# Attention stage with its engine orders rearranged and its causal mask made of 64-row products

## The chip, the cores and the metric

The kernel runs on one core of a Trainium2 chip. The metric is the device time of one execution in microseconds (us). TensorE (PE in the rows; PEld is its weight loads), VectorE (DVE), ScalarE (ACT) and GpSimd (POOL) compute, SyncE (SP) issues DMAs. Each engine works through its own list in order; semaphores order the engines among themselves.

## The reference, cut to what matters

A patch embedding gives 16 sequences of 250 tokens with 256 channels. One causal attention layer (16 heads of 16) and one mixture of 8 experts, top 2, follow.

```
h = tok(x)                                    # 16 x 250 x 256
h = h + attn(layernorm(h))                    # scores -inf above the diagonal, softmax
x2 = layernorm(h); probs = softmax(x2 @ router_w + router_b)
h = h + sum over the top 2 experts of prob * (gelu(x2 @ w1[e] + b1[e]) @ w2[e] + b2[e])
```

## The kernel before, in words

Three stages run one after the other: `tokenizer`, `attention`, `experts`. Each ends in a barrier of all engines. The change touches `attention` alone, which has a setup block and a main block.

**Setup block.** SP loads the attention weights, GpSimd builds constants, among them the masks `mask_q` and `mask_k` (125 rows, 2 x 126 columns, bf16: 0 where a key may be seen, -1e30 elsewhere). The block ends when every engine is through its list.

**Main block.** One sequence is a batch b (16 of them, 250 rows as 2 x 125). The 16 heads are four groups d = 0 to 3, n = 4b + d; q = 0, 1 is one half (two heads) of a group. `body(b, ...)` writes the order of one batch out for each engine; batches 5 to 14 run as a hardware loop, batch 15 (`LAST`) has a body of its own with less work, and a tail of single steps follows. For a group, TensorE does, in this order:

- `scores(n+2, q=0)`: scores of the group two ahead, for its row maxima (`maxima`, `rows_of_max` on VectorE); bank pair BSC
- `scores_t(n, q=0)`: transposed scores of this group with the maxima folded in; bank pair BST; it waits for the exponentials (`exps`, ScalarE) of the half before, which read BST
- `project(n+3)`: queries and keys three groups ahead into BQ and BK; `round_qk` (ScalarE) and `split_qk` (VectorE) split them into a high and a low part
- then work that only one d has: `turn(pay)` at d = 1, `turn_o(1)` at d = 2, `values_of` at d = 0
- `values(n-1)`: probabilities times values into BO_; `copy_o` (ScalarE) moves the result into `os`
- `ranks` at d = 3; `scores(n+2, q=1)`; `turn_o(0)` at d = 1, `turn(on)` at d = 2
- `turn_max(n+1)`: the maxima turned into BQ, when `split_qk` has read it; `augment` (ScalarE) puts them into `qs`
- `compress` at d = 0; `scores_t(n, q=1)`; `out_proj` at d = 2; `turn(xn)` at d = 3

Both kinds of scores go through `masked`. It first writes the mask into each of two banks as a product of the 125 x 125 identity with the mask, and then accumulates the scores: each head pair sits in the partition halves 0-63 and 64-127, and each of the four score products contracts over 64 rows.

```
for a in range(2):
    both = ps[0:TT, bank + a, 0:2 * S].rearrange(...)[:, :, 0:HALF]
    pe.matmul(both, identb[0:TT, 0:TT], mask[:, :, :], start=True, ...)
```

The steps of one batch trail: batch b-1 is normalised, turned and projected (`turn_o`, `norm_o`, `turn(on)`, `out_proj`, `add_res`) and batch b-2 is routed (`ln2`, `turn(pay)`, `route_logits`, `logits`, `choose`, `gates`, `ranks`, `place`) inside the body of b. GpSimd makes the factors of both layer norms (`factors`) and scatters the routed rows (`scatter`: four indirect DMAs). Before the change its order in a batch is scatter, `factors` of `ln2`, `factors` of `ln1`. `p` holds two groups of four heads; `os` has four slots, one for each d, and at d = 2 `copy_o` of group 0 waits until `turn_o(1)` has read the slot. `round_w`/`split_w` convert the expert weights on the side, one part in each group.

**Tail.** After the last group, batches 14 and 15 are finished one after the other, `pads` (nine DMAs of 272 KB) close the row regions when the final counts are known (`pads_ready`), and VectorE builds the table of tiles for `experts`.

## Time and profile before

| what | us |
|---|---|
| three runs: lowest, median, highest | 1143.06, 1144.1, 1144.33 |
| profiled execution: its time | 1141.4 |
| its span, first to last instruction | 1139.4 |
| busy: TensorE, VectorE, ScalarE, GpSimd | 995.7, 673.1, 539.4, 256.8 |

The span starts at 0. The setup block of the attention stage lies at 94 to 106 us, its main block at 106 to 681, the experts after it. A timeline row gives start, length, engine, line, operation, output and inputs, form and count; in square brackets the idle time of the engine just before and what ended it.

### The profile page before, as it was taken

The numbers are of one execution on the slowest core, as the hardware profiler recorded it, in microseconds if no ns is written. First come the engines' busy times: TensorE is split into PE (matmuls) and PEld (weight loads), VectorE is DVE, ScalarE is ACT, GpSimd is POOL, SyncE is SP. The second block draws the span as 40 slices with busy tenths as digits, with TensorE's granted clock in tenths as the row PEclk, the third lists the DMA queues.
The fourth block names the chain that finished last, engine by engine and source line by source line (L and its number), as shares of the span: only waits on it lengthen the run. The fifth ranks groups of instructions, "written<-read, shape, count | busy, mean of one in ns | idle before, by whom it ended". The sixth has DMA issues, their size and how long they took to land. (4 is left out here: it accounts for less than half of the span.)

```text
span 1139.4 us, 27023 instructions
## 1 busy us (share of the span) xinstructions
PE 995.7 (87%) x8478; PEld 816.5 (72%) x8479; DVE 673.1 (59%) x1802; ACT 539.4 (47%) x1057; POOL 256.8 (23%) x286
## 2 busy tenths in 40 slices
PE   3992699999999999998998519999999999999991
PEld 3881566777777777776776317898998989989981
DVE  3112457878888888886875334555555555555550
ACT  1221367777777777775775213333332333323330
POOL 0002000022222222211222321232332333323322
PEclk9996589999999999998997758999999999999996
DMA  3222011122222222221222242232322323323225
GB/s 41 62 62 80 19 38 48 59 72 85 84 84 82 76 83 76 72 78 49 78 72 75 59 131 83 47 57 38 57 51 44 57 38 57 52 43 57 40 36 162
DMA packets 79168, 73.61 MB, mean 65 GB/s; under 512 B 26780, under 2 KB 70614, under 8 KB 78934
## 3 DMA queue, kind: packets, MB, share of 16 engines
q1 hardware_dynamic: 50806, 52.91, 16.7%
q0 software_dynamic: 19424, 19.01, 9.8%
q10 hardware_dynamic: 8896, 1.15, 0.7%
q8 instruction: 25, 0.41, 0.2%
q14 instruction: 17, 0.14, 0.0%
HBM read 43.08 MB, written 33.98 MB: 68 GB/s over the span
## 5 line engine op out<-in xcount | busy, mean ns | idle before, releaser
L1439 ACT ACTIVATE hg<-ps,b1s 128x256 f32<-128x256 f32 x312 | 122.5, 475 | 277.0 <-PE ps L1581 277.0
L1581 PE MATMUL ps<-xs,ws 128*128 128x256 bf16 x1872 | 212.2, 274 | 0.0
L1596 PE MATMUL ps<-ws,hs 128*128 x1872 | 210.6, 273 | 0.0
L1581 PEld LDWEIGHTS ps<-xs,ws 128*128 x1872 | 183.9, 98 | 22.2 <-issue 0.2
L1596 PEld LDWEIGHTS ps<-ws,hs 128*128 128x128 bf16 x1872 | 183.2, 98 | 20.8
L788 POOL DMA_INDIRECT rows<-pay,slot x64 | 82.1, 1283 | 254.4 <-DVE slot L958 221.4
L1542 POOL DMA_INDIRECT acc<-yt,target x78 | 127.8, 1638 | 48.6 <-issue 48.6
L632 ACT ACTIVATE p<-ps 125x752 f32<-125x752 f32 x128 | 101.9, 796 | 33.0 <-PE ps L1122 31.6
L1483 DVE CAST hs<-hg 128x1024 bf16<-128x1024 f32 x78 | 54.2, 695 | 82.6 <-ACT hg L1439 82.6
L1485 DVE TENSOR_TENSOR hs<-hg,hs 128x1024 bf16<-128x1024 f32 x78 | 95.6, 1226 | 2.7
L648 ACT ACTIVATE qs<-ps 2x500 fp32r<-2x500 f32 x128 | 74.2, 580 | 46.2 <-PE ps L1154 44.9
L846 DVE TENSOR_REDUCE mx<-ps 125x2 f32<-125x500 f32 x128 | 85.5, 668 | 0.0
L1107 PE MATMUL ps<-cs,wuh 128*128 128x250 f32 x256 | 73.4, 317 | 0.2 <-ACT qs L648 0.2
L776 POOL TENSOR_TENSOR rstd<-var_e,minus_half 125x2 f32<-125x2 f32 x33 | 24.5, 744 | 200.8 <-DVE var_e L879 200.2
L1109 PE MATMUL ps<-cs,wul 128*128 128x250 f32 x256 | 66.5, 291 | 0.0
L1538 POOL TENSOR_TENSOR target<-toki,zero 128x2 int32<-128x2 int32 x39 | 7.4, 190 | 257.5 <-DVE yt L1499 255.0
L824 DVE TENSOR_TENSOR ws<-wraw,ws 128x512 f32 (+1 forms) x64 | 44.5, 695 | 35.0 <-ACT ws L628 33.5
L1122 PE MATMUL ps<-ks,qs 64*125 64x126 f32 (+1 forms) x512 | 65.1, 334 | 0.0
L845 DVE TENSOR_REDUCE mx<-ps 125x2 f32<-125x252 f32 x128 | 53.2, 415 | 15.9 <-PE ps L1122 15.3
L1117 PE MATMUL ps<-mask_k,identb 125*125 125x252 bf16 x256 | 52.2, 286 | 10.0 <-ACT p L632 10.0
L294 PE MATMUL ps<-wot,hid 128*125 128x256 f32 x256 | 59.8, 379 | 1.2 <-ACT hid L253 1.2
L819 DVE SCALAR_TENSOR_TENSOR qs<-q_r,ccol,ps 128x500 fp32r<-128x500 f32 x64 | 46.6, 728 | 23.2 <-ACT q_r L637 23.2
(201 smaller groups left out, 1597.5 us busy)
## 6 DMA issues: line engine op xcount, KB each, us to landing
wraw<-in_L_ffn_w SPq DMA_DIRECT2D x128, 128.0 KB
tile_in<-rows SPq DMA_DIRECT2D x39, 272.0 KB, 3.0
h_ln<-acc SPq DMA_DIRECT2D x17, 250.0 KB
acc<-hout SPq DMA_DIRECT2D x16, 250.0 KB
h_new<-acc SPq DMA_DIRECT2D x16, 250.0 KB
acc<-h_new SPq DMA_DIRECT2D x16, 250.0 KB
out<-acc SPq DMA_DIRECT2D x1, 4000.0 KB, 14.3
rows<-p SPq DMA_DIRECT2D x5, 272.0 KB, 5.6
```

Source lines behind the costliest of these rows:

```text
L632: act.activation(p[:, g % 2, 2 * q:2 * q + 2, :], ps[0:TT, BST:BST + 2, 0:BS], ACT.Exp, scale=SCALE).then_inc(exp_done, 1)
L648: cp = act.activation(qs[row, g, :, :].rearrange("p a n -> p (a n)"), ps[row, BQ, 0:2 * S], ACT.Copy)
L788: pool.indirect_dma_start(out=rows[:, :], out_offset=bass.IndirectOffsetOnAxis(ap=slot[:, t, c:c + 1], axis=0), in_=pay[u][:, t, :], in_of ...
L846: dve.tensor_reduce(mx[:, 1, 2 * q:2 * q + 2], ps[0:TT, BSC:BSC + 2, HALF:BS], AX.X, ALU.max).then_inc(max_read, 1)
L1107: pe.matmul(o, wuh[k][:, w, :, :, :].rearrange("p a r d -> p (a r d)"), cs[:, k, :], start=True, stop=False)
L1109: mm = pe.matmul(o, wul[k][:, w, :, :, :].rearrange("p a r d -> p (a r d)"), cs[:, k, :], start=False, stop=True)
L1122: mm = pe.matmul(ps[0:TT, bank + a, cols], lhs, rhs, start=False, stop=True, skip_group_check=True)
L1439: ins = act.activation(hg[u][:, j, :], hidden(j), ACT.Gelu, bias=b1s[:, bass.ds(e, 1), j])
L1485: dve.tensor_tensor(hs[u][:, a:b, 1, :], hg[u][:, a:b, :], hs[u][:, a:b, 0, :], ALU.subtract).then_inc(h_split, 1)
L1542: pool.indirect_dma_start(out=acc[:, :], out_offset=bass.IndirectOffsetOnAxis(ap=target[:, t:t + 1], axis=0), in_=yt[u][:, t, :], in_offse ...
L1581: mm = pe.matmul(hidden(j), w, xs[u][:, c, xp, :], start=n == 0, stop=n == 3 * DC - 1)
L1596: mm = pe.matmul(ps[:, BY + u, t * D:(t + 1) * D], hs[u][:, j, hp, t * 128:(t + 1) * 128], w, start=j == 0 and hp == 0 and wp == 0, stop=j ...
```

## The change

It has two parts. **The mask:** `masked` writes it with four products instead of two. Each contracts over 64 rows and stands in the partition half of its head: for c = 0, 1 a unit matrix `unit` (64 x 125) times a mask piece `mask` (64 rows, 124 or 128 columns). The pieces are made by GpSimd in partitions 0-63 and copied to 64-127 by six DMAs at the end of SP's list in the setup block. **The orders:** `p` has three half groups instead of two groups; `os` has a fifth slot, and `copy_o(n-1)` stands in every group with no wait for `turn_o`; GpSimd makes the `ln2` factors ahead of the scatter; the tail is rearranged over other banks, `turn_o(1)` and the turns of the tail write banks of their own, `out_proj` of batch 15 stands ahead of `ranks` of batch 14, `add_res` of batch 15 stands ahead of the placing of batch 14, and the pads' constants are prepared ahead of the last routing.

```
-        mask_q = sb("mask_q", [TT, 2, HALF], BF16)
-        mask_k = sb("mask_k", [TT, 2, HALF], BF16)
+        halves = {"q": (HALF // 2 + 1, 63), "k": (HALF // 2 - 1, 62)}
+        unit = {n: sb(f"unit_{n}", [128, 2, TT], BF16) for n in halves}
+        mask = {n: [sb(f"mask_{n}{c}", [128, 2, w], BF16) for c, w in enumerate((cut, HALF - cut))]
+                for n, (cut, _) in halves.items()}
...
-        p_all = sb("p", [128, 2, 4, BS], F32)
+        p_all = sb("p", [128, 3, 2, BS], F32)
...
+        def half(g, q):
+            return g % 2 if q == 0 else 2
...
-        os_ = sb("os", [128, NG, S], F32)
+        os_ = sb("os", [128, NG + 1, S], F32)
+
+        def os_of(g, u):
+            return os_[:, NG if g == 0 and u else g, :]
...
+        late_x2t = [os_[:, 2 * u:2 * u + 2, :] for u in range(2)]
...
@@ setup, SP
                 load_res(sp, 0)
+                sp.wait_ge(masks_made, 1)
+                for m in (*unit.values(), *mask["q"], *mask["k"]):
+                    sp.dma_start(m[LOW:128, :, :], m[0:LOW, :, :]).then_inc(masks_copied, 16)
                 sp.wait_ge(ccol_in, 64)
+                sp.wait_ge(masks_copied, 16 * 6)
...
@@ setup, GpSimd
+                for n, (_, rows_) in halves.items():
+                    for c, (lo, hi) in enumerate(((0, rows_), (rows_, TT))):
+                        pool.affine_select(out=unit[n][0:LOW, c, lo:hi], in_=unit[n][0:LOW, c, lo:hi],
...
@@ main, SP
-                sp.wait_ge(pads_ready, 1)
+                sp.wait_ge(pad_laid, 1)
                 sp.dma_start(rows[SPARE:SPARE + ROWS, :].rearrange("(p t) w -> p t w", p=128),
                              padding).then_inc(padded, 16)
+                sp.wait_ge(pads_ready, 1)
                 pad(sp, range(0, E, 2))
...
@@ main, ScalarE
-                    act.activation(p[:, g % 2, 2 * q:2 * q + 2, :], ps[0:TT, BST:BST + 2, 0:BS],
+                    act.activation(p[:, half(g, q), :, :], ps[0:TT, BST:BST + 2, 0:BS],
...
-                        if d == 2:
-                            if back1:
-
-                                act.wait_ge(turn_o_ps, 2 * b)
-                            copy_o(n - 2, 0)
                         if d == 1 and back2:
                             copy_turned(x2_ps, b - 2, x2t, x2_turned)
-                        if d == 0 and back1 or d > 1:
-                            copy_o(n - 1, (d - 1) % NG)
+                        if back1 or d > 0:
+                            copy_o(n - 1, (d - 1) % NG, u)
...
-                        round_w(b, d)
+                        if not (last and d == 3):
+                            round_w(b, d)
...
-                copy_o(NG * B - 1, NG - 1)
+                copy_o(NG * B - 1, NG - 1, LAST % 2)
+                round_w(LAST, NG - 1)
                 ln2(LAST - 1, (LAST - 1) % 2)
-                copy_turned(x2_ps, LAST - 1, x2t, x2_turned)
-                copy_turned(turn_n_ps, LAST, ont, on_turned)
+                copy_turned(x2_ps, LAST - 1, late_x2t[0], x2_turned, BST)
+                copy_turned(turn_n_ps, LAST, ont, on_turned, BK)
...
@@ main, GpSimd
                 with pool.Fori(1, (LAST - 1) // 2) as k:
                     for u in range(2):
-                        factors(2 * k + 2 + u, 0, ln1_var, ln1_ready)
+                        factors(2 * k - 1 + u, 1, ln2_var, ln2_ready)
                         scatter(k, u)
-                        factors(2 * k - 1 + u, 1, ln2_var, ln2_ready)
-                factors(LAST + 1, 0, ln1_var, ln1_ready)
+                        factors(2 * k + 3 + u, 0, ln1_var, ln1_ready)
                 for b in (LAST - 2, LAST - 1, LAST):
+                    if b == LAST:
+                        lay_base()
+                    factors(b, 1, ln2_var, ln2_ready)
                     scatter((b + 1) // 2, (b - 1) % 2)
-                    factors(b, 1, ln2_var, ln2_ready)
...
@@ main, VectorE, tail
                 norm_o(LAST, 0)
-                norm_o(LAST, 1)
+                norm_o(LAST, 1, BQ)
+                split_w(LAST, NG - 1)
                 logits(LAST - 1)
                 choose(LAST - 1)
+                add_res(LAST, False)
+                ln2_stats()
                 gates(LAST - 1, (LAST - 1) % 2)
                 take_ranks(LAST - 1)
                 place(LAST - 1, (LAST - 1) % 2)
-                add_res(LAST, False)
-                ln2_stats()
...
@@ main, TensorE
-                def masked(bank, mask, lower, upper):
-
-                    for a in range(2):
-                        both = ps[0:TT, bank + a, 0:2 * S].rearrange("p (k n) -> p k n", k=2)[:, :, 0:HALF]
-                        pe.matmul(both, identb[0:TT, 0:TT], mask[:, :, :], start=True, stop=False,
-                                  skip_group_check=True)
+                def masked(bank, name, lower, upper):
+
+                    cut = halves[name][0]
+                    for c, (lo, hi) in enumerate(((0, cut), (cut, HALF))):
+                        for a in range(2):
+                            rr = slice(a * LOW, (a + 1) * LOW)
+                            both = ps[0:TT, bank + a, 0:2 * S].rearrange("p (k n) -> p k n", k=2)[:, :, lo:hi]
+                            pe.matmul(both, unit[name][rr, c, :], mask[name][c][rr, :, :], start=c == 0, stop=False,
+                                      skip_group_check=True)
...
@@ main, TensorE, tail
-                turn_o(0)
-                pe.wait_ge(o_normed, 2 * B - 1)
-                turn_o(1)
+                turn_o(0, LAST % 2)
+                turn_o(1, LAST % 2, BQ)
                 pe.wait_ge(x2_ready, LAST)
+                turn(pay[(LAST - 1) % 2], x2_ps, BST)
                 pe.wait_ge(o_normed, 2 * B)
-                turn(pay[(LAST - 1) % 2], x2_ps)
+                turn(on, turn_n_ps, BK)
                 pe.wait_ge(x2_turned, LAST)
-                pe.wait_ge(rank_read, LAST - 1)
-                route_logits()
-                turn(on, turn_n_ps)
+                route_logits(late_x2t[0])
+                pe.wait_ge(on_turned, B)
+                out_proj()
                 pe.wait_ge(hot_ready, LAST)
                 ranks()
-                pe.wait_ge(on_turned, B)
-                out_proj()
```

## Rows read from the trace of the kernel before

**Rows 1.** Busy time by stretch of 30 us: PE, PEld, DVE, ACT, POOL, granted clock.

```profile
440.00:470.00 30.00, 28.59 (x256) 21.54 (x254) 24.21 (x79) 22.41 (x41) 7.14 (x8) 1.00 0.25 75
```

**Rows 2.** Timeline of TensorE: two masked products, and two plain products of 256 columns.

```profile
449.34 0.38 PE L1117 MATMUL ps<-mask_k,identb 125*125 125x252 bf16 x2
449.65 0.44 PE L1122 MATMUL ps<-qs,ks 64*125 64x250 f32 x4
450.01 0.43 PE L1117 MATMUL ps<-mask_q,identb 125*125 125x252 bf16 x2
...
475.71 0.28 PE L1162 MATMUL ps<-wvh,cs 128*125 128x256 f32 x1
475.83 0.28 PE L1163 MATMUL ps<-wvl,cs 128*125 128x256 f32 x1
```

**Rows 3.** Timeline of one batch of the loop, all engines: the places where engines hand over.

```profile
462.87 0.42 DVE L867 TENSOR_TENSOR xn<-ps,rden 125x256 f32<-125x256 f32 x1
...
470.14 0.73 DVE L819 SCALAR_TENSOR_TENSOR qs<-q_r,ccol,ps 128x500 fp32r<-128x500 f32 x1
...
471.15 0.65 PE L1154 MATMUL ps<-ident,mxt 125*128 125x125 f32 x4
...
473.97 0.40 PE L1117 MATMUL ps<-mask_k,identb 125*125 125x252 bf16 x2 [0.27 <-ACT p L632]
...
476.54 0.72 DVE L819 SCALAR_TENSOR_TENSOR qs<-q_r,ccol,ps 128x500 fp32r<-128x500 f32 x1
...
477.83 0.43 PE L1154 MATMUL ps<-ident,mxt 125*128 125x125 f32 x2
...
480.21 0.59 ACT L654 ACTIVATE q_r<-ps 128x500 fp32r<-128x500 f32 x1 [0.53 <-PE ps L1170]
...
482.47 1.09 ACT L679 ACTIVATE pay<-h_new,shift,rstd 125x256 f32<-125x256 f32 x2 [0.36 <-DMA rows<-pay,slot]
...
484.75 0.73 DVE L819 SCALAR_TENSOR_TENSOR qs<-q_r,ccol,ps 128x500 fp32r<-128x500 f32 x1 [0.85 <-ACT q_r L637]
...
493.54 0.42 DVE L867 TENSOR_TENSOR xn<-ps,rden 125x256 f32<-125x256 f32 x1
```

**Rows 4.** Timeline of GpSimd and TensorE around 514 us.

```profile
489.67 0.69 POOL L776 TENSOR_TENSOR rstd<-var_e,minus_half 125x2 f32<-125x2 f32 x1 [7.32 <-DVE var_e L879]
...
514.07 1.19 POOL L788 DMA_INDIRECT rows<-pay,slot  x1 [3.60 <-issue]
...
517.56 0.70 PEld L1178 LDWEIGHTS ps<-ident,pay 125*128 125x128 f32 x4 [3.44 <-ACT pay L679]
...
525.91 0.69 POOL L776 TENSOR_TENSOR rstd<-var_e,minus_half 125x2 f32<-125x2 f32 x1 [9.61 <-DVE var_e L879]
```

**Rows 5.** Timeline of TensorE in the last batch.

```profile
612.38 0.62 PE L1178 MATMUL ps<-ident,pay 125*128 125x125 f32 x4 [2.45 <-ACT pay L679]
```

**Rows 6.** Timeline of the tail, all engines.

```profile
634.60 0.69 DVE L824 TENSOR_TENSOR ws<-wraw,ws 128x512 bf16<-128x512 f32 x1 [1.97 <-ACT ws L628]
...
640.42 1.09 ACT L679 ACTIVATE pay<-h_new,shift,rstd 125x256 f32<-125x256 f32 x2 [5.59 <-POOL shift L779]
...
652.97 0.16 DVE L879 TENSOR_SCALAR var_e<-mv 125x2 f32<-125x2 f32 x1
...
656.98 1.09 ACT L679 ACTIVATE pay<-h_new,shift,rstd 125x256 f32<-125x256 f32 x2 [10.15 <-POOL shift L779]
...
666.46 0.37 SPq L617 DMA_DIRECT2D rows<-p  x1
```

**Rows 7.** Timeline at the end of the setup block.

```profile
104.83 0.37 SPq L459 DMA_DIRECT2D rb<-in_L_ffn_router_b  x1
105.24 0.34 SPq L441 DMA_DIRECT2D h_new<-acc  x1
106.13 0.75 DVE L873 BATCH_NORM_STATS2 st<-h_ln 125x6 f32<-125x256 f32 x2 [2.45 <-PEq L443]
```

**Rows 8.** DMA issues, 94 to 112 us: queue, count, KB each, us to landing.

```profile
p<-in_L_attn_W_uq SPq DMA_DIRECT2D x2, 64.0 KB, 2.2
```

More of the change, by code:

```diff
@@ L479, in _ @@
                     pool.memset(w[:, :, :, SPAREB, :].bitcast(F32), 0.0)
-                for m in (mask_q, mask_k, ones):
-                    pool.memset(m[:, :] if m is ones else m[:, :, :], 1.0 if m is ones else 0.0)
+                for m in (*unit.values(), *mask["q"], *mask["k"]):
+                    pool.memset(m[0:LOW, :, :], 0.0)
+                pool.memset(ones[:, :], 1.0)
                 pool.memset(below[:, :], 1.0)
@@ L491, in _ @@
                 pool.drain()
-                pool.affine_select(out=mask_q[:, :, :], in_=mask_q[:, :, :], compare_op=ALU.is_ge, fill=NEG, base=0,
-                                   pattern=[[1, 2], [-1, HALF]], channel_multiplier=1)
-                pool.affine_select(out=mask_k[:, :, :], in_=mask_k[:, :, :], compare_op=ALU.is_ge, fill=NEG, base=0,
-                                   pattern=[[-1, 2], [1, HALF]], channel_multiplier=-1)
+                for n, (_, rows_) in halves.items():
+                    for c, (lo, hi) in enumerate(((0, rows_), (rows_, TT))):
+                        pool.affine_select(out=unit[n][0:LOW, c, lo:hi], in_=unit[n][0:LOW, c, lo:hi],
+                                           compare_op=ALU.not_equal, fill=1.0, base=-1, pattern=[[-1, hi - lo]],
+                                           channel_multiplier=1)
+                for c in range(2):
+                    pool.affine_select(out=mask["q"][c][0:LOW, :, :], in_=mask["q"][c][0:LOW, :, :],
+                                       compare_op=ALU.is_ge, fill=NEG, base=-1 - c,
+                                       pattern=[[1, 2], [-1, mask["q"][c].shape[2]]], channel_multiplier=1)
+                    pool.affine_select(out=mask["k"][c][0:LOW, :, :], in_=mask["k"][c][0:LOW, :, :],
+                                       compare_op=ALU.is_ge, fill=NEG, base=1,
+                                       pattern=[[-1, 2], [1, mask["k"][c].shape[2]]], channel_multiplier=-1)
+                pool.drain()
+                pool.memset(unit["q"][0:1, 1, 0:halves["q"][1]], 1.0)
+                pool.memset(unit["k"][0:1, 0, halves["k"][1]:TT], 1.0)
+                pool.memset(mask["k"][0][0:1, :, :], NEG)
+                pool.drain()
+                pool.nop().then_inc(masks_made, 1)
                 pool.affine_select(out=below[:, :], in_=below[:, :], compare_op=ALU.is_gt, fill=0.0, base=0,
@@ L663, in copy_v, with copy_o, copy_turned @@
                              ).then_inc(v_ready, 1)
[L665 removed]
+                def copy_o(n, g, u):
                     act.wait_ge(pv_ps, n + 1)
[L667 to L669 removed]
+                    act.copy(os_of(g, u), ps[:, BO_, 0:S]).then_inc(o_read, 1)
+                def copy_turned(ready, b, dst, done, bank=BM):
                     act.wait_ge(ready, b + 1)
[L671 removed]
+                    act.copy(dst[:, :, :].rearrange("p c n -> p (c n)"), ps[:, bank, 0:2 * S]).then_inc(done, 1)
                 def exp_logits(b):
@@ L1015, in body @@
                             place(b - 2, u, before == 2)
-                        split_w(b, d)
+                        if not (last and d == 3):
+                            split_w(b, d)
                 for b in range(5):
@@ L1031, in _ @@
                 place(LAST - 1, (LAST - 1) % 2)
-                add_res(LAST, False)
-                ln2_stats()
-                logits(LAST)
-                choose(LAST)
-                gates(LAST, LAST % 2)
-                take_ranks(LAST)
-                place(LAST, LAST % 2)
-                def tt(o, a, b, op):
-                    dve.tensor_tensor(o, a, b, op)
-                    dve.drain()
-                dve.wait_ge(base_ready, 1)
+                dve.wait_ge(base_ready, 5)
                 dve.tensor_copy(part[:, :], part_i[:, :])
@@ L1050, in _, with tt @@
                 dve.drain()
-                dve.tensor_scalar(padding[:, :, D + E], part[:, :], float(NTOK), None, ALU.add)
-                dve.tensor_copy(starts[:, :], count[0:1, :])
-                dve.drain()
-                dve.nop().then_inc(pads_ready, 1)
+                dve.tensor_scalar(padding[:, :, D + E], part[:, :], float(NTOK), None, ALU.add).then_inc(pad_laid, 1)
+                logits(LAST, BSC + 1)
+                choose(LAST)
+                gates(LAST, LAST % 2)
+                take_ranks(LAST, BSC + 1)
+                dve.drain()
+                dve.tensor_copy(starts[:, :], count[0:1, :]).then_inc(pads_ready, 1)
+                place(LAST, LAST % 2)
+                def tt(o, a, b, op):
+                    dve.tensor_tensor(o, a, b, op)
+                    dve.drain()
                 tt(used[:, :], count[0:1, :], region0[0:1, :], ALU.subtract)
```

77 lines of the change are left out of this document (36 added, 41 removed).

## The prediction

> **What bounds the kernel now.** I read the busy time by stretch first, to see where in the attention stage the engines stand; then the waits, to see who hands over to whom; then the timeline of one batch, to follow the handovers round until they close; last the timelines of the odd places (the long step near 514 us, the last batch, the tail, the end of setup). The tokenizer and the experts are not touched, so the experts move as a whole with the end of the attention stage.
>
> In the loop TensorE is busy 28.6 us of 30, VectorE 24.2 and ScalarE 22.4 [rows 1]. That looks like a TensorE bound, but a busy TensorE in this trace includes the tails of products that overlap, and the reader should look at who waits for whom at each handover. Take the time at which VectorE normalises `on`: 462.87, and one batch later 493.54, so a batch is 30.67 us [rows 3]. In between one ring of work closes, and it has five legs:
>
> 1. 462.87 to 471.15, from `norm_o(1)` to `turn_max` of d = 3. TensorE shows no wait here. But a second path runs beside it, over ScalarE and VectorE (copy, `augment`, `exps`, `exp_logits`, `gates`, `split_w`, `maxima`, `add_res`, `split_qk`): its `split_qk` ends at 470.14 + 0.73 = 470.87, and `turn_max` may not overwrite BQ before it. TensorE comes only 0.28 us later.
> 2. 471.15 to 473.97: `augment` and `exps` on ScalarE; `scores_t` waits for them [0.27 us, rows 3].
> 3. 473.97 to 480.21: TensorE does `scores_t`, `project`, `values_of`, `values`, `scores`, `turn_max` (477.83), `compress`; ScalarE waits for it. Beside it VectorE's `split_qk` ends at 476.54 + 0.72 = 477.26 and allows `turn_max` from there.
> 4. 480.21 to 484.75: ScalarE rounds, takes `exps`, `round_w`, waits 0.36 us for `ln2`'s factors, does `ln2`, `exps`, `round_qk`; VectorE waits for it.
> 5. 484.75 to 493.54 + 0.42: VectorE back to back, from `split_qk` of d = 1 to `norm_o(1)`.
>
> So TensorE alone sets leg 3, and leg 1 by 0.28 us; the rest belongs to ScalarE and VectorE. Work taken off TensorE inside legs 2, 4 and 5 is hidden by them.
>
> **The mask's price.** Before, from the mask's start to the first score product takes 449.65 - 449.34 = 0.31 us, and the whole masked product 450.01 - 449.34 = 0.67 [rows 2]. Two plain products of 256 columns follow each other by 0.12 us [rows 2], so two masks of 252 columns stream in 0.24; the other 0.07 is the passage from 128-row to 64-row products. The two halves of a new pair stand in different rows of the array and write different banks, as the score products do, whose row shows four in 0.44 us. If they run side by side, the mask streams 128 + 124 columns, 0.12 us: at best 0.31 - 0.12 = 0.19 us less. At worst the two loads of weights more and the passage, which now lies ahead of the mask, eat it: the four score products, 376 columns, take 450.01 - 449.65 = 0.36, and at that rate 252 columns are 0.24, so 0.07 less; nothing in the trace excludes a loss, which is a rival below. I take 0.19, since `scores_t(n, 0)` comes directly behind other 64-row products and `scores(n+2, 1)` behind products of 17 columns that already stand in another shape.
>
> The Trainium skill, "TensorEngine Tiling (Array Packing)", section "Key Properties", says that changing the tiling mode drains TensorE. The trace agrees with its 0.07 us over the streaming. By that rule the drain is not removed but moved ahead of the mask wherever 128-row work precedes, and if it also held for the two products in leg 3, each would gain 0.12, and the sum below would come out about 2 us higher.
>
> **A batch, leg by leg.** Leg 1: four masked products lie on TensorE's path, 4 x 0.19 = 0.76, but `split_qk` allows 0.28 less a handover of about 0.08: 0.2 us. Leg 3: two masked products, 0.38 us; VectorE's bound there is 477.83 - 477.26 = 0.57 less the same handover, about 0.5, so it isn't reached: 0.4. Leg 4: GpSimd makes the factors of `ln2` ahead of the four scatters, so the wait of 0.36 goes. Together 0.95 us. Bounds: with 0.07 for a mask, 0.2 + 0.14 + 0.36 = 0.7; with VectorE's bound reached 1.05. The scatters do not vanish: 4 x 1.49 us (1.19 and 0.30 idle [rows 4]) now run beside leg 5, and may slow small VectorE instructions there; I put that at 0 to 0.36, what GpSimd being late costs in leg 4. What is late next after `ln2`: the factors of `ln1`, now behind the scatters; their use is two groups later, half of the 30.67 us, so this costs nothing. The new `copy_o` at d = 1 falls into a gap in which ScalarE waits for `turn_max`; without it, it would cost less than 0.59 us, the time of a copy of twice its columns at 480.21 [rows 3]. Taking away the wait of `values` for `copy_o` at d = 2 costs and gives nothing: it lies inside leg 5, and TensorE would stand at `turn(on)` for VectorE anyway; without that cover it would give about the time of such a copy, up to 0.59 us a batch. The third half group of `p` makes `exps(n, 1)` wait for `values(n-1)`, which `copy_o` just ahead of it waits for already. Fourteen batches: 14 x 0.95 = **-13.3 us** (-4 to -15).
>
> **The long step.** One batch takes 525.91 - 489.67 = 36.2 us instead of 30.67: the fourth scatter starts 3.60 us late, the factors of `ln2` stand behind it, ScalarE holds `exps` behind `ln2`, and TensorE waits 3.44 us for `pay` [rows 4]. With the factors ahead of the scatter the same delay falls on the `ln1` factors, which have half a batch. **-5.6 us** (0 if it comes back elsewhere).
>
> **The last batch.** TensorE waits 2.45 us for `pay` [rows 5], partly for the same reason; the factors come some 0.6 us sooner, and the wait for `copy_o` at d = 2, no longer covered by a full VectorE, goes too. **-1.5 us** (0 to -3, with both waits gone whole).
>
> **The tail.** `ln2` sums of batch 14 stand behind `split_w`, which waits 1.97 us and takes 0.69: 2.6 us go. Batch 15's sums are ready at 652.97 + 0.16 = 653.13, `ln2` starts at 656.98, 3.85 later, with a scatter between; power, shift and handovers need about 1.15 (0.69 for the power [rows 4]). So 2.7 us go, and as much for batch 14, whose `ln2` at 640.42 has a scatter ahead too [rows 6]. `out_proj` and `add_res` of batch 15 ahead of the ranking and placing of batch 14: about 2.5, an estimate from some fifteen VectorE steps of 0.16 each with their gaps. The counts are given out ahead of `place` and of the constants: about 1. The pads start at 666.46 [rows 6] and all that follows moves with them: 2.6 + 2 x 2.7 + 2.5 + 1 = 11.5, and I take **-11.3 us** (-7 to -13; the scatter of batch 15 comes behind the start of the pads and may end last).
>
> **Setup.** SP's list ends with a load at 105.24, and the barrier falls at 106.1 [rows 7]. Six copies follow now. Issues are 0.41 us apart there [rows 7], so 2.5 us, and the last must land: 2.2 us for 64 KB [rows 8]. No work covers this; GpSimd, whose list there is short, has the pieces made before SP gets to the copies; if not, it is a wait on top. **+5 us** (+4 to +6; a smaller copy can land sooner).
>
> **Sum.** -13.3 - 5.6 - 1.5 - 11.3 + 5 = -26.7 us. The profiled execution took 1141.4 us, so it would take 1114.7. The median of the runs is 1144.1, 2.7 above it, so the runs should come to **1117 us**. A change under 0.2%, 2.3 us, can hardly be told from none.
>
> **The rivals.**
>
> - *TensorE was the bound after all.* Then all 16 masked products of a batch count, 16 x 0.2 = 3.2 us, 45 a run: 1144.1 - 45 - 5.6 - 1.5 - 11.3 + 5 = 1086. For it: 28.6 of 30 busy. Against it: the three waits of legs 2, 4 and 5.
> - *The loop hardly moves.* The scatters beside leg 5 give back what leg 4 gains, and the mask gains 0.07: 14 x 0.3 = 4, so 1144.1 - 4 - 13.4 = 1127. For it: leg 5 is VectorE back to back. Against it: leg 3 is TensorE's.
> - *The long step stays*, at another wait: 1117 + 5.6 = 1123. For it: its cause, the 3.60 us, is not removed, and I don't know it. Against it: half a batch of slack.
> - *The small products cost more than they save* (slower). If the pairs don't run side by side and each load is seen, a masked product grows by x; per batch 16x against TensorE's 1.4 us free of 30. With x = 0.2: 14 x (3.2 - 1.4) = +25 and 1144.1 + 25 - 13.4 = 1156. It decides from 14 x (16x - 1.4) = 13.4, x = 0.15. Against it: the score products' pairs.
>
> **Chances.** Forecast 0.5 (its own range 1110 to 1121), TensorE bound 0.1, loop hardly moves 0.25, long step stays 0.1, slower 0.05. The range must leave out no more than 2 in 10: TensorE bound and slower outside leave 0.15; the tail's and last batch's bounds widen it to 1100 to 1131. Faster 0.92, within 0.2% 0.03, slower 0.05.
>
> **What would show it.** Mask rows of 128 and 124 columns that start in pairs; the step from a mask to its score near 0.12; a batch of 29.7 us by the `norm_o(1)` row; `scores_t` still waiting for `exps`; no wait above 3 us for `pay`; first attention sums at 111; pads at about 640. Wrong would be: pairs one after the other, or a batch under 29 us, which would mean that the ring was not the bound.

## The result and the profile after

The changed kernel takes **1116.06 us** (median of 4 runs, 1114.12 to 1117.45), the kernel before 1143.58 (median of 4 runs, the three above and one more beside the changed kernel). The ratio is **0.976 (95% interval 0.974 to 0.978)**. The profiled execution took 1114.12 us with a span of 1112.4, against 1141.4 and 1139.4.

To see where the 27.0 us of span went, I cut both profiled executions at events that each has once. *Setup* runs from GpSimd's first instruction after the tokenizer to VectorE's first sums in the main block; the *lead-in* from there to the first exponentials; the *loop* from these to the first exponentials of batch 15; *last and tail* from there to the first tile that the experts load. A *usual batch* is the median over ten batches of the distance of the same exponentials.

| us | setup | lead-in | loop | usual batch | longest batch | last and tail | experts |
|---|---|---|---|---|---|---|---|
| before | 11.34 | 33.50 | 463.72 | 30.68 | 36.48 | 78.58 | 457.46 |
| after | 18.02 | 32.21 | 444.05 | 29.94 | 30.03 | 65.56 | 457.84 |
| difference | +6.7 | -1.3 | -19.7 | -0.74 | | -13.0 | +0.4 |

The busy times of a stretch of the loop, with the columns of [rows 1] (the last three are the granted clock, the DMA share and GB/s):

```profile
440.00:470.00 30.00, 26.62 (x296) 20.75 (x295) 24.88 (x80) 23.00 (x44) 6.63 (x8) 1.00 0.27 80
```

TensorE lost 2 us of work in these 30 us, and the batch became 0.74 shorter: most of what TensorE saves is not on the path. The masks themselves, TensorE's timeline (start, length, line, output and inputs, form, count), against [rows 2]:

```profile
444.33 0.33 PE L1148 MATMUL ps<-mask_k,unit_k 64*125 64x124 bf16 x4
444.46 0.42 PE L1153 MATMUL ps<-qs,ks 64*125 64x250 f32 x4
444.72 0.28 PE L1148 MATMUL ps<-mask_q,unit_q 64*125 64x128 bf16 x4
444.80 0.47 PE L1153 MATMUL ps<-ks,qs 64*125 64x126 f32 x4
```

From the mask to its first score is 444.46 - 444.33 = 0.13 us instead of 0.31, and the next masked product starts after 0.39 instead of 0.67. The four mask products do run in two pairs side by side: the single starts within a pair lie under 0.01 us apart, the two pairs 0.05 to 0.11.

One batch at its handovers, all engines, against [rows 3]:

```profile
427.62 0.42 DVE L895 TENSOR_TENSOR xn<-ps,rden 125x256 f32<-125x256 f32 x1
...
434.88 0.72 DVE L847 SCALAR_TENSOR_TENSOR qs<-q_r,ccol,ps 128x500 fp32r<-128x500 f32 x1
...
435.66 0.65 PE L1185 MATMUL ps<-ident,mxt 125*128 125x125 f32 x4 [0.32 <-DVE qs L847]
...
438.48 0.29 PE L1148 MATMUL ps<-mask_k,unit_k 64*125 64x124 bf16 x3 [0.29 <-ACT p L662]
...
441.79 0.59 ACT L692 COPY v<-ps 125x512 f32<-125x512 f32 x1
...
442.44 1.96 PE L1201 MATMUL ps<-xnt,wd 128*128 128x250 f32 x8
...
444.44 0.59 ACT L684 ACTIVATE q_r<-ps 128x500 fp32r<-128x500 f32 x1 [0.69 <-PE ps L1201]
...
446.48 1.09 ACT L709 ACTIVATE pay<-h_new,shift,rstd 125x256 f32<-125x256 f32 x2 [0.25 <-POOL shift L806]
...
448.77 0.73 DVE L847 SCALAR_TENSOR_TENSOR qs<-q_r,ccol,ps 128x500 fp32r<-128x500 f32 x1 [0.75 <-ACT q_r L667]
...
457.55 0.42 DVE L895 TENSOR_TENSOR xn<-ps,rden 125x256 f32<-125x256 f32 x1
```

By the legs of the prediction: leg 1 is 8.04 us (8.28 before), and `turn_max` now shows that it waits for VectorE's `split_qk`. Leg 2 is 2.82, as before. Leg 3 is 5.96 (6.24): `compress` starts only when ScalarE's `copy_v` ends, at 441.79 + 0.59 = 442.38. Leg 4 is 4.33 (4.54): `ln2` waits 0.25 for GpSimd's shift instead of 0.36. (The row of `ln2` in [rows 3] names a scatter's DMA as what ended the 0.36; but the shift ends at 482.35 there, 0.12 ahead of `ln2`, and 0.11 ahead of it after the change, so it is the shift in both.) Leg 5 is 8.78 (8.79). Together 29.93.

GpSimd around the place of the long step [rows 4]: the fourth scatter is late as before, and what stands behind it now is the factors of `ln1`.

```profile
509.99 1.19 POOL L815 DMA_INDIRECT rows<-pay,slot  x1 [0.30 <-issue]
515.26 1.19 POOL L815 DMA_INDIRECT rows<-pay,slot  x1 [4.07 <-issue]
516.48 0.74 POOL L803 TENSOR_TENSOR rstd<-var_e,minus_half 125x2 f32<-125x2 f32 x1
```

The last batch [rows 5], where TensorE still waits for `pay`:

```profile
594.91 0.16 DVE L907 TENSOR_SCALAR var_e<-mv 125x2 f32<-125x2 f32 x1
...
596.52 1.09 ACT L709 ACTIVATE pay<-h_new,shift,rstd 125x256 f32<-125x256 f32 x2 [1.69 <-POOL shift L806]
...
597.75 1.07 PE L1209 MATMUL ps<-ident,pay 125*128 125x125 f32 x4 [2.73 <-ACT pay L709]
```

The tail [rows 6], VectorE's sums, `ln2` and SP's pads, the spare rows first (631.39) and then the others:

```profile
616.89 0.16 DVE L907 TENSOR_SCALAR var_e<-mv 125x2 f32<-125x2 f32 x1
618.18 1.09 ACT L709 ACTIVATE pay<-h_new,shift,rstd 125x256 f32<-125x256 f32 x2 [0.70 <-POOL shift L806]
...
628.48 0.16 DVE L907 TENSOR_SCALAR var_e<-mv 125x2 f32<-125x2 f32 x1
629.77 1.09 ACT L709 ACTIVATE pay<-h_new,shift,rstd 125x256 f32<-125x256 f32 x2 [5.86 <-POOL shift L806]
...
631.39 0.37 SPq L646 DMA_DIRECT2D rows<-p  x1
...
639.35 4.39 SPq L591 DMA_DIRECT2D rows<-p  x4
```

From the variances to `ln2` it is 1.29 us now for either batch, against 656.98 - 652.97 = 4.01 [rows 6].

The end of setup [rows 7]; below it the landing times of two copies (queue, count, KB, us from issue to landing):

```profile
105.52 0.51 SPq L476 DMA_DIRECT2D unit_q<-unit_q  x1
...
107.99 1.24 SPq L476 DMA_DIRECT2D mask_k<-mask_k  x2
112.70 0.75 DVE L901 BATCH_NORM_STATS2 st<-h_ln 125x6 f32<-125x256 f32 x2 [9.01 <-PEq L455]
```

```profile
mask_k<-mask_k SPq DMA_DIRECT2D x1, 15.5 KB, 3.6
mask_k<-mask_k SPq DMA_DIRECT2D x1, 16.0 KB, 3.6
```

Two issues take 1.24 us, so the last begins near 108.6; it lands 3.6 us later, near 112.2, and VectorE's first sums behind the barrier follow at 112.70.

### The profile page after: what moved, and what is told of

It reads as the page before. It is cut to its first block and busy times, and to the rows that moved or that the text cites. A ratio compares the mean times of both kernels' runs of the same rounds, so it can differ in the third digit from the quotient of the medians.

```text
span 1112.4 us, 28051 instructions
## 1 busy us (share of the span) xinstructions
PE 944.4 (85%) x8990; PEld 792.3 (71%) x8991; DVE 672.4 (60%) x1802; ACT 537.8 (48%) x1057; POOL 256.7 (23%) x299
## 5 line engine op out<-in xcount | busy, mean ns | idle before, releaser
L815 POOL DMA_INDIRECT rows<-pay,slot x64 | 78.0, 1219 | 33.8 <-issue 27.9
L1209 PE MATMUL ps<-ident,xn 125*128 125x125 f32 x132 | 23.0, 301 | 49.4 <-ACT xn L709 27.1
L1153 PE MATMUL ps<-ks,qs 64*125 64x126 f32 (+1 forms) x512 | 62.1, 321 | 0.0
L1148 PE MATMUL ps<-mask_k,unit_k 64*125 64x124 bf16 (+1 forms) x512 | 41.4, 237 | 20.6 <-ACT p L662 20.6
```

The costliest lines, as they stand in the source:

```text
L815: pool.indirect_dma_start(out=rows[:, :], out_offset=bass.IndirectOffsetOnAxis(ap=slot[:, t, c:c + 1], axis=0), in_=pay[u][:, t, :], in_of ...
L1153: mm = pe.matmul(ps[0:TT, bank + a, cols], lhs, rhs, start=False, stop=True, skip_group_check=True)
```

## The experiments

Twelve kernels. Their table comes first; the ratio is to the runs of the kernel before on the same chip, and the stretches are those above. The longest batch may be the first.

| us | median | ratio (95%) | setup | lead-in | loop | usual batch | longest | last and tail |
|---|---|---|---|---|---|---|---|---|
| old mask | 1115.09 | 0.977 (0.975-0.980) | 11.35 | 33.44 | 450.61 | 30.39 | 30.47 | 65.55 |
| mask alone | 1143.66 | 1.000 (0.998-1.002) | 18.22 | 32.25 | 463.83 | 30.72 | 37.59 | 76.66 |
| factors alone | 1134.47 | 0.993 (0.990-0.995) | 11.34 | 33.57 | 455.87 | 30.41 | 31.60 | 78.23 |
| scatter first | 1128.08 | 0.988 (0.985-0.991) | 18.09 | 32.12 | 459.37 | 30.71 | 37.46 | 67.10 |
| four slots | 1118.53 | 0.979 (0.975-0.982) | 17.96 | 32.22 | 448.11 | 29.95 | 31.45 | 66.18 |
| tail: scatter first | 1129.87 | 0.990 (0.986-0.993) | 18.01 | 32.08 | 444.02 | 29.94 | 30.02 | 79.31 |
| tail: place first | 1118.95 | 0.979 (0.976-0.983) | 18.47 | 31.72 | 443.01 | 29.95 | 30.96 | 66.78 |
| tail: both | 1127.46 | 0.988 (0.986-0.990) | 18.36 | 32.26 | 445.41 | 29.95 | 31.07 | 76.61 |
| copies later | 1108.86 | 0.972 (0.969-0.975) | 11.34 | 32.57 | 445.10 | 29.96 | 31.09 | 65.98 |
| values first | 1116.58 | 0.977 (0.974-0.980) | 18.27 | 32.12 | 443.79 | 29.95 | 31.07 | 66.05 |
| sums first | 1112.55 | 0.975 (0.973-0.977) | 18.14 | 32.11 | 442.12 | 29.66 | 30.76 | 64.99 |
| three steps | 1105.96 | 0.967 (0.964-0.971) | 11.36 | 32.27 | 440.76 | 29.52 | 30.66 | 65.05 |

The stretches repeat to some 0.1 us in setup and in the usual batch. The tokenizer ahead of them ends between 94.6 and 98.5 us in these executions, with nothing of it edited, which is a good part of the spread of the runs. In some executions one to three batches are about 1.1 us longer (30.7 to 31.1); the cause is open. The first batch varies too: with nothing of it edited it takes 28.40 us in the changed kernel and 26.27 in the kernel called place first below. So a difference of two loops that comes from one execution each is good to some 2 us, and the usual batch says more.

**Old mask.** The new orders, with the mask as it was: two products over 125 rows, and no pieces and copies in setup. The core of the edit:

```
-                            pe.matmul(both, unit[name][rr, c, :], mask[name][c][rr, :, :], start=c == 0, stop=False,
-                                      skip_group_check=True)
+                        pe.matmul(both, identb[0:TT, 0:TT], mask[:, :, :], start=True, stop=False,
+                                  skip_group_check=True)
```

> The new orders with the old mask (two products over 125 rows, no copies in setup). If the loop is a ring in which TensorE sets only legs 1 and 3, two masked products of 0.28 us more each lengthen leg 3 by 0.28 (0.56 less about 0.26 that lies behind copy_v already) and leg 1 by 0.24: 14 x 0.52 = 7.3 us more in the loop, 6.6 less in setup, so 1117 us, within 3 us of the changed kernel. If TensorE were the bound, 16 masked products a batch at 0.28 would count: 14 x 4.5 = 63 more, 6.6 less, 1172 us. If the mask gained nothing at all in the loop, 1109.5.

Measured 1115.09. The loop is 6.6 us longer than with the new mask (8.3 without the first batch, which is 1.7 shorter here), setup 6.7 shorter: in this change the mask earns about what its copies cost, and nearly the whole gain comes with the orders, within the 2 us or so that the loops vary. TensorE is not the bound; 16 masked products a batch would have cost 63 us.

**Scatter first.** One step put back, in GpSimd's loop.

```
-                        factors(2 * k - 1 + u, 1, ln2_var, ln2_ready)
                         scatter(k, u)
+                        factors(2 * k - 1 + u, 1, ln2_var, ln2_ready)
```

> The changed kernel with one step put back: in GpSimd's hardware loop the scatter stands ahead of the ln2 factors again. If the long step comes from the factors standing behind a late scatter, it returns (5 to 6 us), and leg 4 gets its wait for the factors back, 0.2 us in some 12 batches: +8 us, 1124 us, with a wait of TensorE for pay of over 3 us in the trace. Rival: the long step has another cause (an order elsewhere, the fifth slot of os): it stays away, and only 2 to 3 us are lost, 1118 to 1119 us.

Measured 1128.08: the long step is back, as the first theory says, but the usual batch lost 0.77 us, not 0.2. It is as long as before the change, although the new mask stands in this kernel. The timelines of GpSimd, VectorE, ScalarE and TensorE say why:

```profile
474.08 0.17 DVE L986 CAST slot<-slotf 125x4 int32<-125x4 f32 x1
...
479.83 0.59 ACT L684 ACTIVATE q_r<-ps 128x500 fp32r<-128x500 f32 x1 [0.69 <-PE ps L1201]
480.01 1.19 POOL L815 DMA_INDIRECT rows<-pay,slot  x1 [0.30 <-issue]
...
480.56 0.16 DVE L907 TENSOR_SCALAR var_e<-mv 125x2 f32<-125x2 f32 x1
481.22 0.74 POOL L803 TENSOR_TENSOR rstd<-var_e,minus_half 125x2 f32<-125x2 f32 x1
...
482.67 0.60 ACT L709 ACTIVATE pay<-h_new,shift,rstd 125x256 f32<-125x256 f32 x1 [1.05 <-POOL shift L806]
...
514.09 1.20 POOL L815 DMA_INDIRECT rows<-pay,slot  x1 [3.65 <-issue]
...
517.59 1.09 PE L1209 MATMUL ps<-ident,pay 125*128 125x125 f32 x4 [3.90 <-ACT pay L709]
```

The last scatter ends at 480.01 + 1.19 = 481.20 and the factors start at 481.22, though the variances were there from 480.72. `norm_o(1)` of this batch started at 463.01, so the slots come 11.07 us after it, and the scatters end 7.12 us behind the slots. TensorE's leg 3 is 5.96 us here (473.87 to 479.83), as in the changed kernel, but `ln2` waits 1.05 us instead of 0.36. In the kernel before, the same chain stood beside leg 3 and ended as late after `norm_o(1)`:

```profile
473.95 0.17 DVE L958 CAST slot<-slotf 125x4 int32<-125x4 f32 x1
...
480.10 1.19 POOL L788 DMA_INDIRECT rows<-pay,slot  x1 [0.30 <-issue]
...
480.79 0.47 DVE L879 TENSOR_SCALAR var_e<-mv 125x2 f32<-125x2 f32 x1
...
481.35 0.72 POOL L776 TENSOR_TENSOR rstd<-var_e,minus_half 125x2 f32<-125x2 f32 x1
```

Slots at 473.95 (11.08 after 462.87), last scatter until 481.29, factors at 481.35. So two chains run into leg 4, TensorE's and that of the scatters, and the second was 0.36 us the later one: a saving on TensorE's chain alone only lengthens the wait of `ln2`. The batches of the kernel before show the same without an edit. Three of the ten of its usual batch took 30.38 to 30.40 us: there the last scatter ended 0.31 to 0.48 us ahead of the factors, and `ln2` waited 0.05 to 0.09. In those of 30.67 to 30.69 the scatter ended 0.06 to 0.07 ahead, and `ln2` waited 0.35 to 0.37.

**Mask alone**, in the kernel before: the whole mask part of the change, `p` in three half groups (beside the old `p` the new pieces leave 1104 B of a partition's SBUF where `wraw` needs 2048), and a wait for `values` that the old order needs with them. The edit, cut:

```
+        unit = {n: sb(f"unit_{n}", [128, 2, TT], BF16) for n in halves}
...
-        p_all = sb("p", [128, 2, 4, BS], F32)
+        p_all = sb("p", [128, 3, 2, BS], F32)
...
+                        if d == 1:
+                            act.wait_ge(pv_ps, n)
```

> The kernel before with the new mask alone, and p in three half groups, since it doesn't fit into SBUF otherwise. The run with the scatter ahead again took 30.72 us a batch although it has the new mask: the last scatter ended at 481.20 and the factors of ln2 began at 481.22, so GpSimd's chain from VectorE's slots over four scatters to ln2 sets leg 4 there, beside TensorE's leg 3. By this theory the mask alone gains nothing in a batch (30.6 to 30.75 us), the long step stays, and setup costs 6.6: 1147 to 1150 us, slower than before. By the ring of the prediction, in which TensorE alone sets leg 3: 14 x 0.5 = 7 less, 6.6 more, 1142 us. With TensorE as the bound: 1087.

Measured 1143.66, a ratio of 1.000 (0.998 to 1.002). The batch is 30.72, as the theory of the second chain has it, and not the 30.15 of the ring with TensorE alone in leg 3. The time came out 3 us or more under the theory's: the lead-in is 1.3 shorter and the last batch with the tail 1.9, which it had left out. The profiled execution is 4.2 us above that of before, the medians differ by 0.8; the runs of this kernel spread from 1140.1 to 1147.2, so how much of the setup's price comes back outside the loop stays open within some 3 us.

```profile
478.94 0.17 DVE L983 CAST slot<-slotf 125x4 int32<-125x4 f32 x1 [0.15 <-issue]
...
484.86 1.19 POOL L813 DMA_INDIRECT rows<-pay,slot  x1 [0.30 <-issue]
485.42 0.16 DVE L904 TENSOR_SCALAR var_e<-mv 125x2 f32<-125x2 f32 x1
486.07 0.74 POOL L801 TENSOR_TENSOR rstd<-var_e,minus_half 125x2 f32<-125x2 f32 x1
```

Variances at 485.58, last scatter until 486.05, factors at 486.07: the chain of the scatters again. Leg 3 is 5.95 us (478.73 to 484.68), as short as in the changed kernel, and leg 4 takes it back: 5.11 us instead of 4.54, with `ln2` waiting 1.05. The wait for `values` isn't what holds the batch: scatter first has no such wait and the same 30.71.

**Factors alone**, in the kernel before: the other chain shortened by itself.

```
+                factors(4, 0, ln1_var, ln1_ready)
                 with pool.Fori(1, (LAST - 1) // 2) as k:
                     for u in range(2):
-                        factors(2 * k + 2 + u, 0, ln1_var, ln1_ready)
+                        factors(2 * k - 1 + u, 1, ln2_var, ln2_ready)
                         scatter(k, u)
-                        factors(2 * k - 1 + u, 1, ln2_var, ln2_ready)
-                factors(LAST + 1, 0, ln1_var, ln1_ready)
+                        factors(2 * k + 3 + u, 0, ln1_var, ln1_ready)
```

> The kernel before with one step of the change: in GpSimd's loop the ln2 factors stand ahead of the scatter. The batch should be that of the new orders with the old mask, 30.39 us instead of 30.67, so 14 x 0.28 = 4 less, the long step gone, 5.7 less, and about 1 in the last batch: 1131 to 1133 us. Rival: the fifth slot of os and the three halves of p have a share in it: 1135 or more, with a batch above 30.5.

Measured 1134.47; the batch 30.41 and the long step gone, as expected, and the time 1.5 us above the expected stretch, with a first batch of 31.60. So of the batch's 0.74 us this order alone gives 0.27, the mask alone nothing, and both together all of it.

**Four slots.** The step that I had cost at nothing. The edit, cut:

```
-        os_ = sb("os", [128, NG + 1, S], F32)
+        os_ = sb("os", [128, NG, S], F32)
...
+                        if d == 2:
+                            if back1:
+                                act.wait_ge(turn_o_ps, 2 * b)
+                            copy_o(n - 2, 0, u)
-                        if back1 or d > 0:
+                        if d == 0 and back1 or d > 1:
                             copy_o(n - 1, (d - 1) % NG, u)
...
+                        if d == 1:
+                            act.wait_ge(pv_ps, n)
```

> The changed kernel with os in four slots again, copy_o of group 0 at d = 2 behind turn_o(1), and a wait for values in place of the one that copy_o gave. The prediction cost this step at nothing because legs 5 and 2 cover it. The runs so far show a first batch of 31.1 to 31.6 us where the old order of copy_o stands and of 26 to 28.5 where the new one does. If the cover holds in the loop and is missing in the first batch only, the batch stays at 29.95 and the first takes 2 to 3 us more: 1118 to 1119 us. If the wait counts in each batch, about the 0.37 us of a copy: 14 x 0.37 = 5 more, 1121 us. If the first batch has another reason: 1116.

Measured 1118.53, the usual batch unchanged at 29.95. The first two batches take 31.45 and 28.56 us instead of 28.40 and 27.47, 4.1 together: the cover holds where the loop runs full and is missing at its start. The 4.1 are of one execution each. The way is clear: the four kernels with the old order of `copy_o` have a first batch of 31.1 to 31.6 us and a second of 28.5 to 29.5, of the ten with the new order none has a first above 28.8, and the nine of these with the new mask have a second of 27.3 to 27.5.

**Tail: scatter first; place first; both.** Two orders of the tail put back, GpSimd's and VectorE's.

```
 GpSimd, batches 13 to 15
-                    factors(b, 1, ln2_var, ln2_ready)
                     scatter((b + 1) // 2, (b - 1) % 2)
+                    factors(b, 1, ln2_var, ln2_ready)
 VectorE
-                add_res(LAST, False)
-                ln2_stats()
                 gates(LAST - 1, (LAST - 1) % 2)
                 take_ranks(LAST - 1)
                 place(LAST - 1, (LAST - 1) % 2)
+                add_res(LAST, False)
+                ln2_stats()
```

> The changed kernel with GpSimd's order of the tail put back: the scatter ahead of the ln2 factors for batches 13 to 15. By the prediction's term 2.7 us for each of batches 14 and 15 come back, and up to 1 for batch 13: 1121 to 1122 us, with the start of the pads that much later. Rival: with add_res of batch 15 now ahead of the placing of batch 14, the scatters of batch 14 come so late that the factors of batch 15 stand behind them longer than before: 1123 us or more. Rival on the other side: VectorE's placing hides the factors, 1116 to 1118.

> The changed kernel with VectorE's tail put back in one place: gates, ranks and placing of batch 14 ahead of add_res of batch 15. By the prediction's term 2.5 us come back: 1118 to 1119 us, pads 2.5 later. Rival: add_res waits for out_proj of batch 15 anyway, so VectorE stands idle ahead of it and the placing fits there: 1116 us.

> The changed kernel with both tail orders put back, GpSimd's scatter ahead of the ln2 factors and VectorE's placing of batch 14 ahead of add_res of batch 15. One alone cost 13.7 us (by the stretch from the last exponentials to the experts) and 1.4. If their effects add, 15 us come back and the tail takes 55 us. If the 13.7 come from the two orders crossing each other (the scatters of batch 14 wait for a placing that now stands behind add_res, and the factors of batch 15 wait for the scatters), the two old orders together cost less than the one alone: about the prediction's 2 x 2.7 + 2.5 = 7.9, a tail of 48 us, 1124 us.

Last batch and tail are 13.8, 1.2 and 11.1 us longer. GpSimd's order alone costs far more than its 2 x 2.7; its own timeline and VectorE's:

```profile
616.90 0.16 DVE L907 TENSOR_SCALAR var_e<-mv 125x2 f32<-125x2 f32 x1
...
622.28 0.74 POOL L803 TENSOR_TENSOR rstd<-var_e,minus_half 125x2 f32<-125x2 f32 x1
...
633.73 0.16 DVE L907 TENSOR_SCALAR var_e<-mv 125x2 f32<-125x2 f32 x1
635.90 0.17 DVE L986 CAST slot<-slotf 125x4 int32<-125x4 f32 x1
...
642.78 0.74 POOL L803 TENSOR_TENSOR rstd<-var_e,minus_half 125x2 f32<-125x2 f32 x1
```

Batch 14's factors come 622.28 - 617.06 = 5.2 us behind their variances, and batch 15's 642.78 - 633.89 = 8.9, since its scatters wait for slots that VectorE's new order makes late. With both old orders the crossing is gone and 11.1 is left, more than the 7.9 of the prediction's terms for them. The effects don't add (13.8 and 1.2 alone, 11.1 together): each order is priced only with the other.

**Copies later.** The six copies go behind the first load of the main block, and the barrier of setup no longer waits for them; TensorE waits for them ahead of the first scores.

```
 setup, SP
-                for m in (*unit.values(), *mask["q"], *mask["k"]):
-                    sp.dma_start(m[LOW:128, :, :], m[0:LOW, :, :]).then_inc(masks_copied, 16)
-                sp.wait_ge(masks_copied, 16 * 6)
 main, SP, behind ahead(-1), and main, TensorE, ahead of the first scores
+                for m in (*unit.values(), *mask["q"], *mask["k"]):
+                    sp.dma_start(m[LOW:128, :, :], m[0:LOW, :, :]).then_inc(masks_copied, 16)
+                pe.wait_ge(masks_copied, 16 * 6)
```

> The changed kernel with the six mask copies moved out of setup, behind the first load on SP's list of the main block; TensorE waits for them ahead of the first score product. If setup's 6.6 us are the issue and landing of six copies with nothing beside them, all of it goes, since the first scores come some 20 us after the barrier: 1109.5 us (1108 to 1111). Rival: SP's later loads are pushed back by the copies (0.6 us each) and the first layer norms wait for them, or the copies land late among the other loads, and half or more comes back: 1113 or above.

Measured 1108.86. Setup is 11.34 us, what it was before, and the lead-in grew by 0.4: the copies are all but hidden. The Trainium skill, "DMA: Bandwidth & Descriptors", section "Rules for kernel authors", advises to issue a DMA early, compute, and wait for it late, so that its fixed cost overlaps. This run agrees: 6.7 us of setup are gone.

**Values first.** `copy_v` ahead of `copy_o` at d = 0, so that `compress` starts sooner.

```
                         if d == 0:
+                            if back1:
+                                act.wait_ge(pv_ps, n)
                             copy_v(b, not back1)
+                        if back1 or d > 0:
+                            copy_o(n - 1, (d - 1) % NG, u)
```

> The changed kernel with ScalarE's copy of the values ahead of the copy of the outputs at d = 0, which lets compress start some 0.25 us sooner. If compress and with it round_c is what sets the next leg, 14 x 0.25 = 3.5 less, 1112.5 us. If VectorE's variances (ready at 445.32) over GpSimd's factors to ln2 are as late, which the wait of 0.25 us of ln2 for the shift speaks for, ln2 only waits longer and nothing is gained: 1115 to 1117 us, with that wait near 0.5.

Measured 1116.58, a batch of 29.95: nothing gained, as the second theory says. Leg 3 does become shorter, 5.81 us (470.70 to 476.51) instead of 5.96, but `ln2` now waits 0.42 us for the shift where it waited 0.25:

```profile
477.69 0.61 ACT L658 CAST ws<-wraw 128x512 f32 x1
...
478.72 0.60 ACT L709 ACTIVATE pay<-h_new,shift,rstd 125x256 f32<-125x256 f32 x1 [0.42 <-POOL shift L808]
```

**Sums first**, and **three steps** (copies later, values first, sums first together). VectorE makes the sums of `ln2` ahead of the rows of the maxima.

```
+                        if d == 0 and back2:
+                            ln2_stats()
                         if more:
                             rows_of_max(n + 2)
-                        if d == 0 and back2:
-                            ln2_stats()
```

> The changed kernel with one step: VectorE's sums of ln2 ahead of the rows of the maxima. The copy of the values ahead gained nothing alone (batch 29.95), and with this step and it together the batch is 29.5. If the two chains into leg 4 (compress behind the copy of the values, and the variances over GpSimd) are equally late, this step alone takes away the 0.25 us that ln2 waits and the rest stays: a batch of 29.7, 14 x 0.25 = 3.5 less, 1112.5 us. If VectorE's chain is the only one, the whole 0.45: 1109.5. If it needs the other step as well: 1116.

> Three steps on top of the changed kernel: the mask copies behind setup, the copy of the values ahead, and the sums of ln2 on VectorE ahead of the rows of the maxima, which makes the variances 0.5 us earlier. If the two chains into leg 4 are those two, both shorten: 14 x 0.45 = 6.3 less in the loop, 6.6 less in setup, 1103 us (1101 to 1105), and a batch of 29.4 to 29.6. Rival: a third chain is as late (ScalarE itself, VectorE's splits), and the batch stays at 29.9: 1109 us.

Sums first: 1112.55 and a batch of 29.66, as expected if two chains are about equally late. Three steps: **1105.96 us, ratio 0.967 (0.964 to 0.971)**, a batch of 29.52; this kernel beats both the kernel before and the changed one. The median stands 3 us above the expected 1103, the batch where expected. `ln2` follows `round_w` without a wait there:

```profile
437.51 0.61 ACT L657 CAST ws<-wraw 128x512 f32 x1
...
438.02 1.10 ACT L708 ACTIVATE pay<-h_new,shift,rstd 125x256 f32<-125x256 f32 x2
```

## Why the prediction was right, and where it was not

The forecast of 1117 us was 0.9 us off, and its sum, -26.7 us, stands beside -27.0 of the span. Its parts hold less well than its sum, and that they came out so close together is in part luck: errors of 1 to 5 us cancel in the loop, in the tail, and between setup and the lead-in.

- **The ring and TensorE.** TensorE was not the bound, and most of what it saves is hidden: held. With the old mask the loop lost 6.6 to 8.3 us, of the 63 that 16 products a batch would make. The scatters that now run beside leg 5 cost nothing there: 8.78 us against 8.79.
- **The mask's price.** Pairs side by side, as forecast. By the single starts, from the last `compress` product to the first product behind the mask's scores is 0.89 us before and 0.69 after, within 0.01 us in all 15 such places. So it is 0.19 where 128-row work stands ahead, the value taken; where 64-row work does, it is the 0.28 between the rows. The 0.19 of the prediction is the time from the mask to its score, and that came as 0.17 (0.31 to 0.14). Most of the rest of the 0.28 lies behind the scores, at a passage back to 128-row products that the prediction didn't count: from the last score product to a mask that follows at once it is 0.15 us before and 0.06 after. Where 128-row work stands ahead, as much comes back there: the first mask starts 0.30 us behind the last `compress` product, against 0.21. The Trainium skill, "TensorEngine Tiling (Array Packing)", section "Key Properties", says that a change of the tiling mode drains TensorE. The 0.09 us that came ahead of the mask agree.
- **A batch.** The step that failed is the adding up of the legs. "So TensorE alone sets leg 3" is right of the leg: it is 5.96 us with the new mask, 5.95 with the mask alone, 6.24 before. But what leg 3 saves goes into leg 4 only if nothing else holds `ln2`, and GpSimd's scatters, hanging on VectorE's slots, held it 0.36 us longer than TensorE's chain. The prediction saw this end in leg 4 and took its removal and the mask's saving for terms that stand each for itself. They don't: 0 for the mask alone, 0.27 for the factors alone, 0.74 together. As both were made, the sum came near: 0.74 against 0.95. The rest stayed behind the next chains, `copy_v` (leg 3 gave 0.28, not 0.4; with values first 0.43) and VectorE's variances (leg 4 gave 0.21, not 0.36; with sums first the wait of `ln2` is gone).
- **The loop's 13.3 us** became 19.7 - 5.8 = 13.9, by two errors that cancel: thirteen batches gave 0.7 each, 9.2, where 0.95 stood, and the first two gave 4.7, of which some 4 are the new order of `copy_o` (four slots), cost at nothing in the prediction because leg 5 covers it. The cover doesn't exist yet in the first batches.
- **The long step.** -5.8 against -5.6. The late scatter remains and holds only the `ln1` factors, as forecast; the order of factors and scatter by itself decides (scatter first, factors alone).
- **The last batch.** The step failed: TensorE's wait for `pay` is 2.73 us, not less than 2.45. `ln2` waits there for VectorE's variances (594.91), not for the scatter; in the two kernels with the scatter first again in the tail the wait is 2.86 and 2.74, so the order is worth some 0.1 us there, not 0.6. The stretch became 3.1 us shorter (28.18 to 25.09) and the tail 9.9 (50.40 to 40.47), where 1.5 and 11.3 were forecast; what shortened the last batch by 3.1 was not tested. How the two share their sum, 13.0 against 12.8, moves with the kernel: with the old mask it is 27.29 and 38.26, at the same sum.
- **The tail.** The two orders that can be put back are worth 11.1 together, mis-sized at 7.9; the crossing between them was not seen. What is left for the other steps is 13.0 - 11.1 = 1.9, where 3.6 and the last batch's 1.5 stood. That the sum holds (13.0 against 12.8) is luck: the two orders were put 3.2 too low, the other steps some 3 too high.
- **Setup.** +6.7 instead of +5, outside its own bounds: issues of 0.6 us, not 0.41, and a landing of 3.6, not 2.2. The loads that gave these prices came from DRAM, the copies go from SBUF to SBUF; whether this makes them slower, or the loads of 250 KB that are still under way, was not tested. The lead-in gave 1.3 back, which the prediction had not counted; with the old mask it stays at 33.44, so it comes with the new one.
- **The signs.** The step from a mask to its score (0.13), the wait of `scores_t` for `exps` (0.29) and the pads (639.35) came as named. The batch (29.94, not 29.7) and the first sums (112.70, not 111) did not, and in the tail TensorE still waits 4.30 us for `pay` once, where it waited 7.20.

## What to carry to other kernels

Where two chains run into the same wait and end within some tenths of a microsecond, shortening the earlier one gains nothing, and shortening the later one only what lies between them (0.27 us of 0.74 here). Price such edits together, and look for the second chain at the releaser's own predecessor, here the scatter ahead of the factors. A step that is free in the full loop can still be worth microseconds in its first batches and in the tail, where its cover isn't there. A few small copies ahead of a barrier cost their issues and their landing in full (6.7 us here), and next to nothing behind it.

## What the runs showed of the hardware

The late scatter is not an event of one execution: in all 14 profiled executions, of 14 kernels, it is the 40th indirect scatter that starts late, by 3.60 to 4.53 us, at times from 508.9 to 521.3, and no other second, third or fourth scatter of a batch starts late. The cause was not tested.

In the kernel before, VectorE's last two sums of `ln2` (`less_mean`, `var_e`) took 0.46 to 0.59 us instead of 0.16 to 0.17 in 8 of the 16 batches: each time they ran beside the fourth scatter, and each time they ended 0.02 to 0.03 us ahead of its end. Mask alone and scatter first show it in three batches each; with the factors ahead of the scatters `var_e` took 0.16 us in every batch. Why the scatter holds them was not tested.

A copy of some 16 KB from SBUF to SBUF, into the other 64 partitions, took 3.0 to 3.6 us to land in setup, longer than the 2.2 us of a 64 KB load [rows 8]; behind setup, where the six copies follow each other as closely, the `mask_k` copies landed in 2.4 to 2.5 and the `mask_q` copies in 2.8 to 3.0.
